# Sorting graph edges by lane and tile: prefixes of counts taken in PSUM, and equal lanes found by TensorE

### What does this kernel compute?

```python
edge_index = jnp.stack([src, dst])
x = x + _L0_gnn_ref(_layernorm(x), ..., edge_index)   # agg = segment_sum(x[nbr], dst); mean; two projections
x = x + _L0_ffn_ref(_layernorm(x)[None], ...)[0]      # 8 experts, top 2
x = x + _L1_gnn_ref(_layernorm(x), ..., src, dst)     # edge scores, softmax over src, segment_sum
x = x + _L1_ffn_ref(_layernorm(x)[None], ...)[0]      # 16 experts, top 2
```

### Which lines change?

The counting loop's matrix products run over the columns that follow as well and accumulate, so that a piece's counts leave PSUM as prefixes over its 13 columns (`local`, FP16); the last entry is the piece's total. One scan of the 26 x 33 totals (with zeros in `going` that restart it at each bin) replaces the 26 scans, and `base` (start plus the totals of the pieces before) is kept by piece, split in `base_high` and `base_rest`. In the second loop VectorE adds `base_rest` to `local` (`blend`). The mask of earlier edges comes from TensorE: `square` multiplies the lane mask of a column by itself, which gives 1 where two edges share a lane, on top of a matrix `later_h` (0 where one edge precedes the other, -1 elsewhere), and ScalarE clips the sum at zero. GpSimd has no work in either loop. The masks of the counting loop are shared between VectorE (10 or 11 columns) and ScalarE (2 or 3). x is loaded once the edges have landed; its moments are taken inside the second loop, one tile a piece, and the tile numbers of the slots at the end. `low_b` has 8 buffers in place of 4, and the lane lists are written ahead of the loads of the weights.

The diff, cut to its core:

```diff
+    AHEAD = 2 * DEPTH
+    LATER = (2, 3, 2, 3)
+    GROUPS = ((0, 4), (4, 7), (7, 10), (10, PIECE))
+    NG = len(GROUPS)
 ...
 # SyncE
+                sp.wait_ge(low_ready, 1)
+                for g in range(4):
+                    sp.dma_start(low_d[g * ROWG:(g + 1) * ROWG, :], low_rows[:, g, :]).then_inc(low_out, 16)
 ...
+                with sp.Fori(1, NP // AHEAD) as i:
+                    for s in range(AHEAD):
+                        sp.wait_ge(lane_ready, AHEAD * (i - 1) + s + 1)
+                        spread(AHEAD * i + s, s)
 # ScalarE
                 act.wait_ge(cleared, 1)
+                act.wait_ge(loaded, 160)
                 load_nodes(act, x, a["x"], x_in)
+                def make(n, s):
+                    act.wait_ge(tiled, n + 1)
+                    act.wait_ge(counted, n + 1)
 ...
+                    nc.scalar.activation(tiles[:, s, :], in_tile[...], ACT.Copy).then_inc(tiles_ready, 1)
+                    first = PIECE - LATER[s]
+                    for j in range(first, PIECE):
+                        last = nc.scalar.activation(same[:, s, j * P:(j + 1) * P], c["count_h"][:, 0:P], ACT.Abs, scale=-1.0,
+                                                    bias=low_f[:, bass.ds(n * PIECE + j, 1)])
 ...
+                    nc.scalar.activation(mine, mine, ACT.Relu, scale=-1.0, bias=c["ones"][:, 0:1]).then_inc(act_ready, 1)
+                def keep(n, s):
+                    act.wait_ge(counted, DEPTH + n + 1)
 ...
+                    nc.scalar.activation(local[:, bass.ds(n, 1), 1:, :]..., ps[s][:, 0:PIECE * BINS], ACT.Copy).then_inc(kept, 1)
 ...
+                with act.Fori(0, NP // DEPTH) as i:
+                    for s in range(DEPTH):
+                        n = DEPTH * i + s
+                        act.wait_ge(looked, n + 1)
+                        nc.scalar.activation(tiles[:, s, :], in_tile[...], ACT.Copy).then_inc(tiles_ready, 1)
+                        for g, (lo, hi) in enumerate(GROUPS):
+                            act.wait_ge(squared, NG * n + g + 1)
+                            nc.scalar.activation(earlier[:, s, lo * P:hi * P], sq[g][:, 0:(hi - lo) * P], ACT.Relu).then_inc(earlier_ready, 1)
 # TensorE: counting
+                            last = nc.tensor.matmul(by_bin(ps[s][:, j * BINS:PIECE * BINS]), same[:, s, j * P:(j + 1) * P],
+                                                    tiles[:, s, j * BINS:(j + 1) * BINS].unsqueeze(1).to_broadcast([P, PIECE - j, BINS]),
+                                                    start=(j == 0), stop=(j == PIECE - 1))
 # TensorE: looking
+                def square(n, s):
+                    pe.wait_ge(lane_ready, n + 1)
+                    for g, (lo, hi) in enumerate(GROUPS):
+                        pe.wait_ge(earlier_ready, NG * n + g + 1)
+                        nc.tensor.matmul(sq[g][:, 0:(hi - lo) * P]..., ident_h[:, :],
+                                         later_h[:, :].unsqueeze(1).to_broadcast([P, hi - lo, P]), start=True, stop=False)
+                        for j in range(lo, hi):
+                            hot = lane_hot[:, s, j * P:(j + 1) * P]
+                            last = nc.tensor.matmul(sq[g][:, (j - lo) * P:(j - lo + 1) * P], hot, hot, start=False, stop=(j == hi - 1))
+                        last.then_inc(squared, 1)
+                def look(n, s):
+                    pe.wait_ge(rest_ready, n + 1)
+                    pe.wait_ge(tiles_ready, NP + n + 1)
+                    pe.wait_ge(earlier_ready, NG * (n + 2))
+                    pe.wait_ge(picked, n + 1)
 ...                    # three products a column, as before; high is [128, 26] for all columns of a piece
+                with pe.Fori(0, NP // DEPTH - 1) as i:
+                    for s in range(DEPTH):
+                        square(DEPTH * i + s + 1, (s + 1) % DEPTH)
+                        look(DEPTH * i + s, s)
 # VectorE
+                def see(s, turn):
+                    ve.wait_ge(low_in[s], turn)
+                    nc.vector.tensor_scalar(lane_hot[:, s % DEPTH, :], low_b[:, s, :], c["lane_f"][:, 0:1], None, ALU.is_equal).then_inc(lane_ready, 1)
+                def blend(n, s):
+                    nc.vector.tensor_copy(high[:, s, :], base_high[:, bass.ds(n, 1), :]...)
+                    nc.vector.tensor_tensor(by_bin(rest[:, s, :]), local[:, bass.ds(n, 1), 0:PIECE, :]...,
+                                            base_rest[:, bass.ds(n, 1), :].to_broadcast([P, PIECE, BINS]), ALU.add).then_inc(rest_ready, 1)
 ...
+                nc.vector.tensor_copy(begun[:, :, 1:], local[:, :, PIECE, :].rearrange("p n t -> p t n"))
+                nc.vector.tensor_tensor_scan(whole, going[...], whole, 0.0, ALU.mult, ALU.add)
 ...
+                with ve.Fori(1, NP // AHEAD) as i:
+                    for s in range(AHEAD):
+                        n = AHEAD * i + s
+                        pick(n - lag, (s - lag) % DEPTH)
+                        see(s, 16 * i + 16)
+                        blend(n, s % DEPTH)
+                        if s < AHEAD - 1:
+                            norm.count(nc, x, 2 + (AHEAD - 1) * (i - 1) + s)
```

More of the change, by code:

```diff
@@ L246, in sort_edges @@
         low_i = m.sb("low_i", [ROWG, 4, P], I32)
-        low_rows = m.sb("low_rows", [ROWG, 4, P], BF16)
+        low_rows = m.sb("low_rows", [ROWG, 4, P], FP16)
         col_i = m.sb("col_i", [P, EC], I32)
         part_i = m.sb("part_i", [P, 2, EC], I32)
[L250 to L253, removed]
+        low_col = m.sb("low_col", [P, EC], FP16)
+        tile_col = m.sb("tile_col", [P, EC], FP16)
+        in_tile = m.sb("in_tile", [P, EC, BINS], FP16)
+        local = m.sb("local", [P, NP, PIECE + 1, BINS], FP16)
         pos = m.sb("pos", [P, EC])
[L255 to L262, removed]
-        chosen = m.sb("chosen", [P, PIECE, BINS])
+        low_b = m.sb("low_b", [P, AHEAD, PIECE * P], FP16)
+        lane_hot = m.sb("lane_hot", [P, DEPTH, PIECE * P], FP16)
+        same = m.sb("same", [P, DEPTH, PIECE * P], FP16)
+        earlier = m.sb("earlier", [P, DEPTH, PIECE * P], FP16)
+        tiles = m.sb("tiles", [P, DEPTH, PIECE * BINS], FP16)
+        high = m.sb("high", [P, DEPTH, BINS], FP16)
+        rest = m.sb("rest", [P, DEPTH, PIECE * BINS], FP16)
+        ident_h = m.sb("ident_h", [P, P], FP16)
+        later_h = m.sb("later_h", [P, P], FP16)
+        chosen = m.sb("chosen", [P, PIECE, BINS])
+        begun = m.sb("begun", [P, BINS, NP + 1])
+        going = m.sb("going", [P, BINS, NP + 1])
+        base = m.sb("base", [P, NP, BINS])
+        base_high = m.sb("base_high", [P, NP, BINS], FP16)
+        base_rest = m.sb("base_rest", [P, NP, BINS], FP16)
+        total = m.sb("total", [P, BINS])
         start = m.sb("start", [P, BINS])
@@ L284, in sort_edges, with by_bin @@
         past_ready = m.sem("past_ready")
[L285 to L288, removed]
+        low_in = [m.sem(f"low_in{s}") for s in range(AHEAD)]
+        tiles_ready, lane_ready, rest_ready = m.sem("tiles_ready"), m.sem("lane_ready"), m.sem("rest_ready")
+        squared, earlier_ready = m.sem("squared"), m.sem("earlier_ready")
         looked, picked = m.sem("looked"), m.sem("picked")
-        end, act_same = m.sem("end"), m.sem("act_same")
+        end = m.sem("end")
         tick = m.sem("tick")
-        prior_v = prior[:, :].rearrange("p (c t) -> p c t", t=BINS)
         full = E - 3 * ROWG * P
+        def by_bin(cols):
+            return cols.rearrange("p (c t) -> p c t", t=BINS)
         with nc.Block() as block:
@@ L327, in _ @@
+                sp.wait_ge(w_in, 64)
             @block.gpsimd
             def _(pool):
-                pool.wait_ge(cols_ready, 1)
-                pool.sem_inc(tick, 1)
-                with pool.Fori(0, NP // DEPTH) as i:
+                nc.gpsimd.memset(local[:, :, 0, :], 0.0).then_inc(emptied, 1)
+                nc.gpsimd.memset(going[:, :, 1:], 1.0).then_inc(emptied, 1)
+                nc.gpsimd.memset(going[:, :, 0:1], 0.0).then_inc(emptied, 1)
+                nc.gpsimd.memset(begun[:, :, 0:1], 0.0).then_inc(emptied, 1)
@@ new lines, in _ @@
+                pool.wait_ge(emptied, 4)
+            @block.scalar
+            def _(act):
+                nc.scalar.activation(ident_h[:, :], c["ident"][:, :], ACT.Relu).then_inc(named, 1)
+                act.wait_ge(cleared, 1)
+                act.wait_ge(loaded, 160)
+                load_nodes(act, x, a["x"], x_in)
+                def make(n, s):
+                    act.wait_ge(tiled, n + 1)
+                    act.wait_ge(counted, n + 1)
+                    act.sem_inc(tick, 1)
+                    nc.scalar.activation(tiles[:, s, :], in_tile[:, bass.ds(n * PIECE, PIECE), :].rearrange("p c t -> p (c t)"), ACT.Copy).then_inc(tiles_ready, 1)
+                    first = PIECE - LATER[s]
+                    for j in range(first, PIECE):
+                        last = nc.scalar.activation(same[:, s, j * P:(j + 1) * P], c["count_h"][:, 0:P], ACT.Abs, scale=-1.0,
```

(161 more changed lines are left out.)

139 lines of the change are left out of this document (28 added, 111 removed).

### Where does the old version spend its time?

The page is one execution under the profiler, slowest core; times in us unless marked ns, Lnnn a source line. Parts: engine busy times, 40 slices in busy tenths (PEclk is TensorE's granted clock), DMA queues, the critical chain, the costliest instruction groups (busy, mean ns, idle before and its releaser), DMA issues. The chain is left out here.

```text
span 3095.5 us, 61722 instructions
## 1 busy us (share of the span) xinstructions
PE 2168.2 (70%) x14307; PEld 1751.7 (57%) x14308; DVE 1814.9 (59%) x4133; ACT 1311.0 (42%) x3175; POOL 1574.6 (51%) x1534
## 2 busy tenths in 40 slices
PE   1123997667766659999914788888983588859980
PEld 1122453334444349999913787778872477649970
DVE  6898997333333363333347667666668788653336
ACT  4453122333333243433403566666652688332321
POOL 4265001777777603333301777777750699415540
PEclk9999998666666669999956778887776799769995
DMA  2021001553333431111131777877770588642215
GB/s 77 0 99 56 16 17 36 186 186 104 105 105 104 94 122 35 36 35 37 32 100 44 216 222 225 230 224 222 218 168 0 189 269 264 208 148 70 71 55 169
DMA packets 186277, 371.15 MB, mean 120 GB/s; under 512 B 31070, under 2 KB 71560, under 8 KB 185970
## 3 DMA queue, kind: packets, MB, share of 16 engines
q1 hardware_dynamic: 122764, 212.14, 20.7%
q0 software_dynamic: 53760, 148.67, 18.2%
q10 hardware_dynamic: 9702, 9.75, 0.9%
HBM read 278.62 MB, written 91.83 MB: 120 GB/s over the span
## 5 line engine op out<-in xcount | busy, mean ns | idle before, releaser
L910 POOL DMA_INDIRECT scores_rows<-h_gnn,scores_index x440 | 454.6, 1033 | 136.5 <-issue 123.0
L977 PE MATMUL sum_ps<-weightsL_w 128*128 128x256 f32 x880 | 379.2, 581 | 190.4 <-DMA weightsL_w<-y_gnn,sum_index 108.8
L910 POOL DMA_INDIRECT weightsL_w<-y_gnn,sum_index x440 | 416.8, 947 | 132.7 <-issue 126.7
L977 PEld LDWEIGHTS sum_ps<-weightsL_w 128*128 128x128 f32 x880 | 226.2, 283 | 342.9 <-issue 310.7
L992 DVE TENSOR_TENSOR sums_acc<-sums_acc,sum_ps 128x256 f32 x440 | 185.3, 421 | 372.2 <-PE sum_ps L977 329.7
L1960 PE MATMUL scores_diff_ps<-all_ident,scores_rows 128*128 128x128 f32 x880 | 326.8, 371 | 58.5 <-DMA scores_rows<-h_gnn,scores_index 54.3
L1962 PE MATMUL scores_diff_ps<-scores_minus,scores_node 128*128 128x128 bf16 x2640 | 352.7, 253 | 0.0
L1536 PE MATMUL expertsL_hid_ps<-sums_acc,expertsL_w 128*128 128x128 f32 x2816 | 337.5, 277 | 4.0 <-DVE sums_acc L1604 2.8
L1536 PEld LDWEIGHTS expertsL_hid_ps<-sums_acc,expertsL_w 128*128 128x128 f32 x2816 | 327.2, 193 | 4.5 <-issue 4.4
L1586 ACT ACTIVATE sums_acc<-expertsL_hid_ps,expertsL_b 128x128 f32<-128x128 f32 x704 | 197.6, 372 | 304.8 <-PE expertsL_hid_ps L1536 304.4
L1962 PEld LDWEIGHTS scores_diff_ps<-scores_minus,scores_node 128*128 128x128 bf16 x2640 | 310.6, 132 | 26.8
(11 more groups left out here) (414 smaller groups left out, 4143.9 us busy)
## 6 DMA issues: line engine op xcount, KB each, us to landing
saved_gnn<-scores_rows SPq DMA_DIRECT2D x220, 264.0 KB
sum_rows<-saved_gnn SPq DMA_DIRECT2D x220, 264.0 KB, 3.2
weightsL_w<-in_L_ffn_W SPq DMA_DIRECT2D x16, 1024.0 KB, 8.6
weightsL_w<-in_L_ffn_w SPq DMA_DIRECT2D x32, 512.0 KB, 9.8
scores_lanes<-slot_lanes SPq DMA_DIRECT2D x44, 320.0 KB, 5.2
sort_low_b<-low_lanes SPq DMA_DIRECT2D x32, 416.0 KB, 3.5
combineL_ys<-ys_L SPq DMA_DIRECT2D x48, 256.0 KB, 2.8
weightsL_w<-y_gnn,sum_index POOLq DMA_INDIRECT x440, 2.8
```

The costliest lines, as they stand in the source:

```text
L910: pool.indirect_dma_start(out=self.rows[s] if isinstance(self.rows, list) else self.rows[:, s, :], out_offset=None, in_=table[:, :], in_of ...
L977: last = nc.tensor.matmul(ps[s % banks][:, 0:D], pick[h][:, s % HALF, :], g.rows[s], start=True, stop=True)
```

### How fast was the old version?

| | before |
|---|---|
| median of the timed runs | 3090.01 us |
| profiled execution, its own time / its span | 3097.2 us / 3095.5 us |
| mean granted TensorE clock of it | 0.821 |
| busy: TensorE, weight loads, VectorE, ScalarE, GpSimd | 2168.2, 1751.7, 1814.9, 1311.0, 1574.6 us |
| end of the sort (its last VectorE instruction starts) | 293.83 us |
| first VectorE instruction of the next stage | 297.70 us |

### What was expected?

VectorE was taken to bound the second loop, in a sort everything after waits for. Savings of 8 + 1 + 32 + 29, less about 4, made 66 us: 3026 us predicted, range 3003 to 3060.

### Did it help?

Change in run time: -3.2%.

The kernel now takes 2989.94 us (median of 4 runs, 2989.71 to 2990.33) against 3089.54 us (median of 4, 3082.98 to 3092.14): a ratio of 0.9676, 95% interval 0.9665 to 0.9688. That is 99.6 us less, where 64 was forecast and 3003 us was the low end of the range.

The account below looks back on a forecast made before the run.

Parts of the forecast that it names:

- a microsecond off the sort is one off the end: Sort: everything after waits for it, so a microsecond saved there is about one off the whole time; faster at 0.94.
- 8 us from edge lists that no longer share the queues with x: Start of the sort: with x sent later, the edge lists VectorE waits 18.85 us for land some 8 us sooner.
- 32 us from one scan of totals and a base by piece: Between the loops: one scan over 858 totals, a 32-piece base and four blends take about 12 us, not 44.
- At most 1 us from the counting loop: Counting loop: it gets the bin masks inside and both mask-making engines stay as full, so no more than 1 us.
- 3.4 us a piece in the second loop, 29 us saved: Second loop, VectorE bounding: 4.33 us a piece falls to 3.4 without the comparison; 32 times 0.9, 29 us saved.
- loses little contention: Second loop: VectorE's remaining 1.96 us a piece loses little contention; with GpSimd silent the lane mask takes 0.65 us.
- Its 0.95: Second loop: the added blend and share of moments cost VectorE about 0.95 us a piece.
- 4 us lost to moments and tile numbers at the end: Sum of the terms: about 4 us taken off for moments and tile numbers moved to the end.
- The strongest way to slower: Next stage, some 215 us: busier TensorE loses its clock earlier; at 0.65 up to 100 us more, about 3125; slower: 0.04.

### Why was the prediction wrong in size?

The measured gain is 99.6 us, and in the traces the sort ends 102.6 us sooner; the forecast was 3026 us, 64 less (its terms add up to 66), and 3003 at the lowest. **Its main cause is that VectorE, which sets the pace of the second loop, is freed twice there**: of the comparison of lanes, and of GpSimd, whose work in that loop held VectorE's instructions up. The loop and its end went from 142.1 to 91.9 us, and a piece from 4.21 to 2.60 us. That VectorE set the pace before as well is read from its timeline, in which its idle time in the loop names no other engine. With the comparison alone put back (21 pieces, 1892 ns each) the sort took 46.4 us more; with GpSimd's old work alone put back, on data that nothing reads, 24.0 us more; with both, 64.0 us more.

Point by point:

- **The direction, and that a microsecond off the sort is one off the end**: right. What follows the sort took 2793.0 us against 2797.8, within the spread of 15 us that this part shows over seven profiles.
- **8 us from edge lists that no longer share the queues with x**: right in size. They landed 9.7 us sooner, and with that one wait alone put into the old kernel it took 3083.4 us against 3092.73, a ratio of 0.9967. What they shared were the DMA engines, busy throughout from 6 to 15 us before, and not a queue.
- **32 us from one scan of totals and a base by piece**: right. 43.8 us between the loops became 11.4; this is read from the traces, and no run undid it alone.
- **At most 1 us from the counting loop, because both engines that make masks stay full**: wrong; it was 10.6 us. VectorE was not full there: before, it waited 9.4 us for TensorE in that loop of 69 us, and 8.3 us of its work at the loop's end were moments of x, which the change moved into the second loop. ScalarE was busy for 66.5 of the 69 us, 10.3 of them in 8 table loads of 1283 ns, one a turn. The bin masks, 11.4 us in one instruction ahead of the loop, could go into VectorE's free time. With the bin masks put back ahead of the new loop, the loop kept its length (69.7 us against 70.4) and the next stage began 11.6 us later. That ScalarE could take over the copies of the bin masks from GpSimd (32 of 476 ns are 15.2 us) without a longer loop goes with the table loads, of which none is left in the loops after, and with the lane masks of 80 columns in place of 104 (26.4 us in place of 31.2); this was read from rows, and no run tried it alone. The Trainium skill, page "ScalarE: Activation LUTs", section "What ACT_TABLE_LOAD costs", gives about 1283 ns for the load, and the trace agrees to the nanosecond.
- **3.4 us a piece in the second loop, 29 us saved**: this is the step that failed most. It was said that what is left of VectorE's work "loses little contention" with GpSimd silent. It lost much. The lane mask fell from 1033 to 653 ns on average, 0.38 us a piece. The blend and the share of the moments cost 0.68 us from start to start, not 0.95. And a piece before was 4.21 us and not 4.33 (52 us hold about 12.3 pieces, not 12), which is 0.12. Together they are 0.77 of the 0.80 us by which the forecast of a piece was too high. The forecast took what is left from VectorE's busy time before, with the masks at their mean, named the free mask of 0.65 us, and did not take the difference off. Its 0.95 came without a working; it is near the sum of the three lengths after (0.17, 0.33 and 0.43), each of which starts before the one in front has ended. The loop and its end saved 50.2 us where 29 less 4 were forecast: 25 of the missing 36 us; the counting loop has 10 of them.
- **4 us lost to moments and tile numbers at the end**: about right. From the last lane mask (180.15) to the next stage it is 15.0 us; before (286.41), 11.3.
- **The strongest way to slower, a TensorE whose clock falls earlier and stretches the next stage**: its first half happened, its second did not. TensorE was busy 39.08 of 40 us in the second loop at a granted clock of 1.00, and right behind the loop the clock was 0.50 for some 30 us (186 to 216), where before it was 1.00. But the first 16 us of the next stage took 16.0 us at either clock, and the products that place the edges started from 211.1 to 405.7 us after and from 313.7 to 508.4 us before, 194.6 and 194.7 us. From about 218 the clock was 1.00 again, and it fell to 0.64 behind those products as it had to 0.65 before.

How GpSimd held VectorE up is seen in the kernel with GpSimd's work put back. At one piece the select ran from 142.71 to 144.37; the lane mask, which takes 0.65 us alone, started at 143.27 and ended at 144.81, that is 0.44 us after the select. In all 24 pieces in which the mask started 0.16 to 0.90 us into the select, it ended 0.43 to 0.45 us after it; in the kernel before, masks that started 0.57 to 1.26 us into the select ended 0.44 or 0.45 us after it in the same way. The Trainium skill, page "SBUF — State Buffer", section "Who interferes with whom", says that a VectorE instruction in one of its two-port modes and a GpSimd instruction take a shared pair of ports for the whole instruction, and that the one that comes second fully blocks. These rows agree with that rather than with a shared bandwidth. The same section says that an operation of two SBUF inputs contends with GpSimd's reads; the comparison took 1892 ns with GpSimd silent and 2555 with it busy, which agrees too. Before, it was GpSimd's subtraction that 21 of the 24 comparisons met, and they ended 1.73 to 1.76 us after it.

### What carries over to other kernels?

Work on an engine that is off the critical path is not free if it slows the engine that is on it: read the mean of a group against its fastest instances while the neighbour is silent (here 1033 ns against 650), and count the difference as a gain when the neighbour's work goes. Before a stage is called full on two engines, look at what each waits for there: the one with waits for the other can take up work that stands ahead of the loop. And start a bulk load such as x behind the small loads that the chain of work begins with; that one wait was worth 10 us of 3090.

### What did the runs show of the hardware?

Putting back GpSimd instructions with no reader cost 24.0 us, slightly more than the 22.4 us by which 28 lane masks grew (653 to 1453 ns), and far more than the mean before (1033 ns) had led to expect: how much a VectorE instruction loses depends on how early in the select it starts. A mask that met the select ended 0.43 to 0.45 us after it, and a comparison 1.73 to 1.75 us after it, whether they started early or late in it (0.16 to 0.90 us and 0.14 to 1.21 us). Where a comparison stood ahead of the lane mask, the comparison took the delay (2.73 us in place of 1.89) and the mask none (0.64), so that the two costs did not add: 64.0 us together, 70.4 singly. Half the granted clock cost nothing where TensorE waited for VectorE: the first 16 us of the next stage, with 26 products in either kernel, took 16.0 us at 1.00 and at 0.50.
